# Moving SBUF tiles so that TensorE's weights and moving rows lie 256 bytes apart modulo 512

## What was changed

Three small tiles move. `e_bias` (4 bytes per partition) and `slots` (32 bytes) now come before `m_hi`; `beats` (512 bytes) comes before `e_st`, with an unused tile `space` of 256 bytes after it. No instruction, wait or transfer differs in kind, count or order.

```diff
         bias_sb = sb("bias_sb", [P, C])
+        e_bias = sb("e_bias", [2 * GROUP, 1])
+        slots = sb("slots", [1, NB], I32)
+
         m_hi = sb("m_hi", [P, C, ER], F32R)
         m_lo = sb("m_lo", [P, C, ER], F32R)
         ext = [sb(f"ext{i}", [P, C, GROUP]) for i in range(2)]
...
-        e_bias = sb("e_bias", [2 * GROUP, 1])
+        beats = sb("beats", [P, ER], F32R)
+        sb("space", [P, HALF])
         e_st = sb("e_st", [STACK, T], F32R)
-        slots = sb("slots", [1, NB], I32)
-        beats = sb("beats", [P, ER], F32R)
         ahead = sb("ahead", [P, T], F32R)
```

## What the kernel has to compute

```python
# conditioning: full product and one LoRA adapter for each batch entry
base_out = jnp.einsum('bti,oi->bto', x, W) + b          # W 2048 x 2048
lora_h   = jnp.einsum('bti,bir->btr', x, lora_As[adapter_mapping])
y = base_out + jnp.einsum('btr,bro->bto', lora_h, lora_Bs[adapter_mapping]) * SCALING
# top-1 mixture of 8 experts of rank 16
logits = jnp.einsum('bsd,ed->bse', y, route_w)
topk_v, topk_idx = jax.lax.top_k(logits, 1)
route_weight = jax.nn.one_hot(topk_idx[..., 0], 8) * topk_v
h   = jnp.einsum('bsd,erd->bser', y, A)
out = jnp.einsum('bser,eor->bso', route_weight[..., None] * h, Bw)
return x + out
```

## Where the time went without the edit

| | before |
|---|---|
| median of 3 runs | 287.46 us |
| the profiled execution's own time | 286.74 us |
| its span in the profile | 284.9 us |
| PE busy | 279.7 us (98%) |
| PEld (weight loads, beside PE) busy | 225.2 us (79%) |
| DVE busy | 202.1 us (71%) |
| ACT busy | 112.7 us (40%) |
| DVE busy from 140 to 160 us | 16.97 of 20 us |
| granted TensorE clock, whole run | 0.998 of full speed |

### One profiled run, no edit

One profiled execution on the slowest core, in us unless ns is written; L12 is line 12 of the kernel. 1 busy time (PEld: TensorE's weight loads), 2 busy tenths in 40 slices (PEclk: granted clock), 3 DMA queues, 4 the chain that ended last, 5 costly groups with the idle time before them and its releaser, 6 DMA issues.

```text
span 284.9 us, 4395 instructions
## 1 busy us (share of the span) xinstructions
PE 279.7 (98%) x1699; PEld 225.2 (79%) x1699; DVE 202.1 (71%) x234; ACT 112.7 (40%) x166; POOL 12.6 (4%) x44
## 2 busy tenths in 40 slices
PE   8999999999999999999999999999999999999994
PEld 5999999996766885888588758857885888588993
DVE  0052200077598998799789969996998798699975
ACT  0001300196776532734274355427433641453300
POOL 7300030000000000000000000000000000000000
PEclk9999999999999999999999999999999999999999
DMA  7999999999990157859957993999399769626768
GB/s 258 406 406 395 401 411 412 373 403 414 419 420 31 75 222 256 334 162 409 397 214 268 423 369 139 381 383 397 125 385 388 284 194 408 282 121 259 283 234 287
DMA packets 19303, 88.52 MB, mean 311 GB/s; under 512 B 2378, under 2 KB 4818, under 8 KB 11474
## 3 DMA queue, kind: packets, MB, share of 16 engines
q1 hardware_dynamic: 16128, 85.15, 76.7%
q10 hardware_dynamic: 3154, 3.09, 3.3%
HBM read 54.60 MB, written 33.55 MB: 309 GB/s over the span
## 4 chain that ended last, share of the span: by engine, by line
PE 93%; DVE 2%; DMA 2%; SPq 1%; issue 0%; DVEq 0%
PE bank_out L687 14%; PE bank_h L763 11%; PE bank_h L764 10%; PE bank_h L765 10%; PE bank_e L748 10%; PE bank_out L725 10%; PE bank_out L726 10%; PE bank_out L724 10%; DVE x_ring L622 2%; DMA w_ring<-W 2%; PE bank_e L687 1%; PE bank_l L700 1%; PE bank_l L687 1%; PE bank_r L687 1%; PE bank_h L687 1%; PE bank_r L783 1%
## 5 line engine op out<-in xcount | busy, mean ns | idle before, releaser
L427 ACT ACTIVATE x_hi<-x_ring 128x1024 fp32r<-128x1024 f32 (+1 forms) x72 | 69.0, 966 | 64.6 <-PE bank_h L765 64.1
L529 DVE TENSOR_TENSOR x_lo<-x_ring,x_hi 128x1024 fp32r<-128x1024 f32 (+1 forms) x72 | 78.8, 1103 | 10.2 <-ACT x_hi L427 9.5
L622 DVE TENSOR_TENSOR x_ring<-bank_out,x_ring 128x1024 f32<-128x1024 f32 (+1 forms) x71 | 78.5, 1108 | 1.6 <-PE bank_out L726 1.2
L763 PE MATMUL bank_h<-x_hi,m_hi 128*128 128x512 f32 (+1 forms) x144 | 53.7, 373 | 0.0
L764 PE MATMUL bank_h<-x_lo,m_hi 128*128 128x512 f32 (+1 forms) x144 | 52.9, 367 | 0.0
L765 PE MATMUL bank_h<-x_hi,m_lo 128*128 128x512 f32 (+1 forms) x144 | 52.8, 367 | 0.0
L725 PE MATMUL bank_out<-wh_lo,bw_hi 128*128 128x512 f32 (+1 forms) x143 | 52.6, 368 | 0.0
L724 PE MATMUL bank_out<-wh_hi,bw_hi 128*128 128x512 f32 (+1 forms) x143 | 52.5, 367 | 0.0
L726 PE MATMUL bank_out<-wh_hi,bw_lo 128*128 128x512 f32 (+1 forms) x143 | 52.5, 367 | 0.0
L763 PEld LDWEIGHTS bank_h<-x_hi,m_hi 128*128 128x128 f32 x144 | 27.0, 188 | 11.4 <-issue 5.9
L687 PE MATMUL bank_out<-pt,w_ring 128*128 128x136 f32 x288 | 34.5, 279 | 0.0
(11 more groups left out here) (94 smaller groups left out, 186.3 us busy)
## 6 DMA issues: line engine op xcount, KB each, us to landing
x_ring<-xT SPq DMA_DIRECT2D x32, 1024.0 KB, 7.7
outT<-x_ring SPq DMA_DIRECT2D x28, 1024.0 KB, 4.8
w_ring<-W SPq DMA_DIRECT2D x30, 512.0 KB, 11.0
outT<-x_ring SPq DMA_DIRECT2D x12, 256.0 KB, 2.8
x_ring<-loraB ACTq DMA_DIRECT2D x8, 128.0 KB, 10.4
la<-loraA ACTq DMA_DIRECT2D x8, 128.0 KB, 13.0
x_ring<-BwT SPq DMA_DIRECT2D x1, 1024.0 KB, 11.6
pt<-PT SPq DMA_DIRECT2D x3, 272.0 KB, 9.1
```

Of the source, the lines that this page charges most:

```text
L427: act.activation(out, in_, ACT.Copy).then_inc(done, 1)
L529: dve.tensor_tensor(out, a, b, ALU.subtract).then_inc(done, 1)
L622: dve.tensor_tensor(x, out_banks(u, j), x, ALU.add).then_inc(v_out, 1)
L763: mm(h, m_hi[:, c, :], hi, start=(c == 0), stop=False)
```

## Measured

New time over old: 0.9962, so close to no change.

The kernel after the change takes 286.44 us (median of 6 runs, 286.07 to 286.69), the kernel before 287.46 us (median of 6 runs, 286.71 to 287.86). The ratio is 0.9962, 95% interval 0.9948 to 0.9977: about 0.4% faster, or 1.0 us.

A forecast was written before the change was run, and what follows sets the result against it. TensorE was taken to bound the kernel. About 2.3 us gained on the bulk of products, at most 0.2 us on the small ones and nothing in stage one led to 285.2 us, range 280.0 to 288.3.

The forecast's parts named there:

- the sign that distances matter: Passes on `e_st` and `ahead`: 397 and 400 ns at other weight distances against 392 at 192; called weak, no proof.
- That TensorE bounds the kernel and its step passes through nearly one for one: Whole kernel: TensorE carries 93% of the chain that ends last, so a changed step moves the time nearly as much.
- That the distance between the addresses matters at all: TensorE products: weight load may meet moving rows in SBUF, by address distance; 5 to 8 ns fit a placement.
- 2 to 3 ns a product, 889 times: Bulk of products behind stage one, weights going from distance 192 to 256: a gain of about 2.3 us.
- The reasoning for that size: Long and short products: twice the short step less the long leaves about 5 ns each, some 4.5 us in all.
- Placing the small tiles alike, "at most 0.2 us": Some 23 products on `e_st` and `ahead`: making all distances alike saves at most 8 ns each, 0.2 us.
- The strongest way to the slower side, that 192 is the best place: Bulk products: 256, a quarter period off, costs 3 ns each, 2.7 us: 290.1 us; slower by over 0.5% had 0.09.

## Afterwards

### Why the prediction was off, and what the change does

The main cause of the measured gain: the weights of the large fp32r products (`m_hi`, `m_lo`, `bw_hi`, `bw_lo`) now stand 256 instead of 192 bytes beyond the moving rows (`x_hi`, `x_lo`, `wh_hi`, `wh_lo`; modulo 512), and in a settled stream, at least 12 such passes behind the last interruption, a pass of 512 columns starts 226.7 ns after the one before it instead of 228.9. That was shown by moving those weights and not the small tiles (with `g_st`, `ext` and `la`, which lie among them), which gave 286.27 us against 287.33 (ratio 0.9957, 0.9942 to 0.9972), and by three counter-tests: moving only the small tiles (`e_st`, `beats`, `ahead`) gave 287.38, moving every tile by 64 bytes, so that addresses changed and distances did not, 287.47, both against 287.33 us, and putting the weights at distances 64 and 128 gave 289.48 and 289.12 against 287.04 us.

The prediction was 285.2 us, with a range of 280.0 to 288.3; measured were 286.44 us. The direction and the range held, the gain was 1.0 us instead of 2.3. By the bands of the forecast, a gain of 0.4% lies within 0.5%, which had a chance of 0.41, and not in the favoured band of over 0.5% faster, which had 0.50. The direction owes something to luck: no row showed the distance 256, and the sign that distances matter proved misleading. Of the other distances tried, one (448) changed nothing (287.43 against 287.33 us), and two (64 and 128) made the kernel slower.

- **That TensorE bounds the kernel and its step passes through nearly one for one**: right. The passes behind stage one took 0.78 us less by the traces, and the medians fell by 1.0 us. With the weights at distances 64 and 128 these passes took 2.0 and 2.3 us more, and the medians rose by 2.4 and 2.1 us.
- **That the distance between the addresses matters at all**: right, and far more regular than thought. The steps form fixed cycles.
- **"2 to 3 ns a product, 889 times"**: the step that failed, a size that no row supported, taken as one number for long and short passes. The settled long pass did gain 2.2 ns, but over all 672 long ones, those behind an interruption among them, it was 1.6 ns (155.61 to 154.52 us). The short ones became 1.7 ns longer each (22.65 to 22.96 us). So 1.09 us came in and 0.32 us went out again; with 0.01 us of the small products that is 0.78 us, where the prediction had 2.3.
- **The reasoning for that size**: the constant part of a step, twice the short less the long, was read as one cost, about 5 ns, that the placement would lower for both lengths. By settled steps it was 2 x 117.7 - 228.9 = 6.5 ns (the rounded timeline had given 117 for the short step) and became 2 x 120.0 - 226.7 = 13.3 ns while the kernel got faster. So it is no measure of what a placement costs. Why long and short passes move in opposite directions, no run shows.
- **The passes on `e_st` and `ahead` (25 small products that pick the expert), whose 397 and 400 ns against 392 were read as a weak sign of the distance**: misleading. With the large weights 448 bytes beyond the moving rows, the distance at which the pass on `ahead` had shown 400 ns, the steps were those at 192 to within 1 ns or so. These few passes are also dear at a uniform distance: with weights at 192 throughout and `e_st` and `ahead` on the raster of the other moving rows they still showed durations of mostly 396 to 398 ns, against 392 or so of their neighbours.
- **Placing the small tiles alike, "at most 0.2 us"**: about nothing. Alone it took 0.03 us off a batch entry of 26.5 us; on top of the moved weights it added 0.05 us (26.27 to 26.32), since the second product on `e_st` took 236 instead of 231 ns, the pass behind it 234 instead of 228, and the eight passes after that were off the cycle.
- **The strongest way to the slower side, that 192 is the best place**: not so for 256, but the worry was sound. Two other distances cost 2.1 and 2.4 us. The reading behind it fell: it took 192 and 448, which lie 256 bytes apart, for different, and they gave the same steps. And 256 is only 64 bytes from 192, a quarter of a period of 256 but an eighth of one of 512, which that reading needs.

The Trainium skill, on the page "TensorE: Matmul & The Clock Gate", section "Step-by-step: what each phase is for", says that TensorE has two SBUF read ports of its own, so that loading the next weights takes no read bandwidth from the running matmul. No run here measures a port; what the traces show is that the same instructions with the same data ran at settled steps from 226.7 to 233.3 ns, by the distance between the two operands. If that comes from their reads, which is argued below and not shown, the two reads are not fully independent. The same page, section "Back-to-back issue gap", puts the gap of an isolated pass at N / 2.4 + 2.5 ns, some 216 ns for 512 columns as an estimate by that page; the traces lie above it: the best mean of a settled fp32r stream here was 226.7 ns.

What stays open is how this comes about inside the chip. A meeting of the two read streams in SBUF fits: the distance counts, modulo 256 as far as 192 and 448 show, while moving every tile by 64 bytes left the steps as they were, and so did a DMA share that rose from 0.08 to 1.01. No run observed it, so it is argued and not shown. Also open are the distances that are no multiple of 64, the distance 0, and whether 256 is a period beyond the one pair 192 and 448.

### What to carry to other kernels

In a kernel bound by a stream of fp32r products that each load new weights, the place of the tiles is worth trying: here it moved the time over a span of 3.5 us in 287 (from 1.1 us below the kernel before to 2.4 us above it) without touching one instruction, so a new tile ahead of the weights can cost 0.8%. Read the starts of successive passes rather than busy sums, each column count for itself, since the distance that was best here for 512 columns (256) was the slowest for 256 columns, 120.2 ns in the mean against 116.1 at distance 64. Fix the distance of the large operands first, by a pad; the few small products aren't worth it.

### What the runs showed that was not expected

- The steps are periodic to about a nanosecond: 226, 229, 232 with the weights at 192, and 227, 227, 226 at 256. The cycle at 192 was unchanged between a DMA share of 0.08 and of 1.01.
- An interruption can cost beyond its own length. Behind the products on `e_st`, with the full change, the next nine steps of 512 columns summed to 2085 ns, where nine settled ones take 2040. With the large weights moved and the small tiles left in their old places (`e_st` 224 bytes beyond the other moving rows), the same nine took 2041: there the less even placement was the better one.
- Only the fp32r passes reacted. The weights of L748 (float32, 32 weight columns) moved by 64 bytes as well, and its 256 passes took 28.57 us both times. In stage one the float32 passes of 136 columns have moving chunks 544 bytes apart, so the distance changes by 32 modulo 256 from chunk to chunk, and yet in the kernel before all 281 steps between neighbouring passes from `pt` into `bank_out` were 115 or 116 ns. The row of these passes, with durations that are all 279 ns:

```profile
L687 PE MATMUL bank_out<-pt,w_ring x288: 279/279/279, 12.2 to 67.9; 128*128 128x136 f32 x144
```
